# Four graph layers in one kernel: another order of loads in two passes, and another layout of the edge attributes in the preparation

### What is the reference?

```python
def _edge_weights(edge_attr, w1, b1, w2, b2):      # edge_attr: 100000 x 48
    h = jax.nn.relu(edge_attr @ w1 + b1)           # 48 -> 48
    return h @ w2 + b2                             # 48 -> 320
...
w = _edge_weights(edge_attr, fc0_w1, fc0_b1, fc0_w2, fc0_b2)
wa = w[:, :NS * NS].reshape(E, NS, NS)
wb = w[:, NS * NS:].reshape(E, NS, NV)
x = node_attr[dst]
msg_s = jnp.einsum('ei,eij->ej', x, wa) * inv
msg_v = jnp.einsum('ei,eij,ec->ejc', x, wb, sh1) * inv
msg = jnp.concatenate([msg_s, msg_v.reshape(E, NV * 3)], axis=-1)
out = _seg_mean(msg, src, N)                       # first tensor pass
...
w = _edge_weights(edge_attr, fc1_w1, fc1_b1, fc1_w2, fc1_b2)
s = s0[dst]
v = v0[dst]
...                                                # second tensor pass, again a mean over src
```

### What does the change do?

In the tensor passes the loads of `turned` and of `hidden` become two functions, and the queue issues `turned` of the next group ahead of `hidden` of the present one. In the preparation the 48 attributes of tiles 0 to 3 of a group go to partitions 0 to 47 and those of tiles 4 to 7 to partitions 64 to 111 of one PSUM bank, one bank for each buffer, by products with the identity in place of transposes. The copy from PSUM then takes 112 partitions x 512 in place of 48 x 1024. The first layer has its weights loaded twice, at partitions 0 and 64, and its two products read one range of partitions each. `hidden` is filled with ones once more after the preparation, since the copy now also writes rows 48 to 63.

```diff
-        wfc1 = sb("wfc1", [D48, 2 * D48])
+        wfc1 = sb("wfc1", [EP, 2 * D48])
...
-            load(wfc1[:, :], fcw1)
+            for v in range(2):
+                load(wfc1[HALF * v:HALF * v + D48, :], fcw1)
...
-                with sp.Fori(0, SSTEPS) as i:
-                    for s in range(2):
-                        if name in ("ten1", "ten2"):
-                            n = 0 if name == "ten1" else 1
-                            sp.wait_ge(q.weights_ready, 4 * earlier[name] + 8 * i + 4 * s + 4)
-                            sp.sem_inc(loads_begun, 1)
-                            for v in range(2):
-                                sp.dma_start(
-                                    hidden[HALF * v:HALF * v + D48, s, 0:G // 2 * EP].rearrange("p (u e) -> p u e", e=EP),
-                                    hidden_of[n * D48:(n + 1) * D48, wide_group(2 * i + s)].rearrange(
-                                        "p (u v e) -> p u v e", v=2, e=EP)[:, :, v, :]).then_inc(q.hidden_in[s], 16)
-                        sp.wait_ge(q.found, earlier[name] + 2 * i + s + 1)
-                        sp.sem_inc(loads_begun, 1)
-                        sp.dma_start(turned[:, s, :], of[:, wide_group(2 * i + s)]).then_inc(q.turned_in[s], 16)
...
+                def turned_load(i, s):
+                    sp.wait_ge(q.found, earlier[name] + 2 * i + s + 1)
+                    sp.sem_inc(loads_begun, 1)
+                    sp.dma_start(turned[:, s, :], of[:, wide_group(2 * i + s)]).then_inc(q.turned_in[s], 16)
+
+                def hidden_load(i, s):
+                    n = 0 if name == "ten1" else 1
+                    sp.wait_ge(q.weights_ready, 4 * earlier[name] + 8 * i + 4 * s + 4)
+                    sp.sem_inc(loads_begun, 1)
+                    for v in range(2):
+                        sp.dma_start(
+                            hidden[HALF * v:HALF * v + D48, s, 0:G // 2 * EP].rearrange("p (u e) -> p u e", e=EP),
+                            hidden_of[n * D48:(n + 1) * D48, wide_group(2 * i + s)].rearrange(
+                                "p (u v e) -> p u v e", v=2, e=EP)[:, :, v, :]).then_inc(q.hidden_in[s], 16)
+
+                if name in ("ten1", "ten2"):
+                    turned_load(0, 0)
+                    with sp.Fori(0, SSTEPS - 1) as i:
+                        turned_load(i, 1)
+                        hidden_load(i, 0)
+                        turned_load(i + 1, 0)
+                        hidden_load(i, 1)
+                    turned_load(SSTEPS - 1, 1)
+                    hidden_load(SSTEPS - 1, 0)
+                    hidden_load(SSTEPS - 1, 1)
...
             def ea_part(i, s):
                 act.wait_ge(prep_turned, 2 * i + s + 3)
                 act.wait_ge(hidden_made, 2 * i + s + 1)
-                A.copy(ea_t[0:D48, s, :], banks(0, 2)[0:D48, :]).then_inc(ea_copied, 1)
+                A.copy(ea_t[0:HALF + D48, s, 0:512], bank(s)[0:HALF + D48, :]).then_inc(ea_copied, 1)
...
                 for j in range(G):
-                    last = M.transpose(banks(0, 2)[0:D48, j * EP:(j + 1) * EP], cell[:, s, j, CELL - D48:CELL],
-                                       ident[:, :])
+                    last = M.matmul(bank(s)[HALF * (j // 4):HALF * (j // 4) + D48, j % 4 * EP:(j % 4 + 1) * EP],
+                                    cell[:, s, j, CELL - D48:CELL], ident[:, :], start=True, stop=True)
...
             def hidden_part(i, s):
-                pe.wait_ge(ea_copied, 2 * i + s + 2)
+                pe.wait_ge(ea_copied, 2 * i + s + 3)
                 pe.wait_ge(hidden_kept, 2 * i + s + 1)
                 for h in range(2):
-                    last = M.matmul(bank(2 + h)[0:2 * D48, :], wfc1[:, :], ea_t[0:D48, s, h * 512:(h + 1) * 512],
+                    rows = slice(HALF * h, HALF * h + D48)
+                    last = M.matmul(bank(2 + h)[0:2 * D48, :], wfc1[rows, :], ea_t[rows, s, 0:512],
                                     start=True, stop=True)
...
-            pe.sem_inc(ea_copied, 1)
+            pe.sem_inc(ea_copied, 2)
...
+            link(V.memset(hidden[:, :, 0:G // 2 * EP], 1.0))
```

More of the change, by code:

```diff
@@ L302, in gnn_kernel @@
         earlier_dma = {name: 16 * SSTEPS * (0 if name == "gcn2" else turn) for name, turn in turn_of.items()}
-        N_LOADS = 1 + 2 + len(brow) + 1 + 4 + KB * 5
+        N_LOADS = 1 + 2 + len(brow) + 2 + 4 + KB * 5
         EDGE_LOADS = ((src_i, src), (dst_i, dst), (w_in, eweight), (type_i, etype))
@@ new lines, in _ @@
+                if name in ("ten1", "ten2"):
[8 more added lines that the diff above has]
+                    hidden_load(SSTEPS - 1, 1)
+                else:
+                    with sp.Fori(0, SSTEPS) as i:
+                        for s in range(2):
+                            turned_load(i, s)
+                            if name == "edge":
+                                sp.wait_ge(q.found_taken, earlier[name] + 2 * i + s + 1)
+                                sp.sem_inc(loads_begun, 1)
+                                sp.dma_start(ring_ea9[:, s, :, 1:ND8 + 1],
+                                             by_tile[:, group_of(2 * i + s), NM:NM + ND8]).then_inc(q.ea_in[s], 16)
```

### What did one profiled run look like?

One profiled execution on the slowest core, in us unless ns is written; L12 is line 12 of the kernel. 1 busy time (PEld: TensorE's weight loads), 2 busy tenths in 40 slices (PEclk: granted clock), 3 DMA queues, 4 the chain that ended last, 5 costly groups with the idle time before them and its releaser, 6 DMA issues. The chain is left out here.

```text
span 7822.4 us, 160548 instructions
## 1 busy us (share of the span) xinstructions
PE 5480.3 (70%) x42188; PEld 3545.8 (45%) x42189; DVE 5130.1 (66%) x8797; ACT 3328.8 (43%) x8343; POOL 2598.3 (33%) x3632
## 2 busy tenths in 40 slices
PE   4444447999666666777677777777767777757776
PEld 1222223444344444555455544544445555545555
DVE  8666664333787676555555557777777778765555
ACT  0333333333111112666566654444434444436665
POOL 1777773000233332111111114444433333321111
PEclk9767666665555555555555556566667777766666
DMA  4111114655443221111111111111111111112221
GB/s 177 48 48 48 48 48 127 192 186 183 128 123 112 60 63 43 42 41 40 32 42 41 41 39 52 50 51 52 52 40 45 45 45 45 45 33 44 44 44 39
DMA packets 482696, 522.81 MB, mean 67 GB/s; under 512 B 173225, under 2 KB 264487, under 8 KB 482664
## 3 DMA queue, kind: packets, MB, share of 16 engines
q1 hardware_dynamic: 425448, 418.83, 19.0%
q10 hardware_dynamic: 32128, 77.83, 2.8%
q0 software_dynamic: 25088, 25.74, 1.0%
HBM read 356.63 MB, written 165.58 MB: 67 GB/s over the span
## 5 line engine op out<-in xcount | busy, mean ns | idle before, releaser
L948 PE MATMUL ps<-parts,turned 128*128 x16992 | 1730.8, 265 | 917.9 <-DMA turned<-turned_dst 536.5
L948 PEld LDWEIGHTS ps<-parts,turned 128*128 128x128 bf16 x16992 | 1398.6, 116 | 1418.9 <-issue 1190.8
L614 ACT ACTIVATE od<-iota,lo_ring 128x128 bf16<-128x128 f32 x4720 | 1443.2, 388 | 1387.3 <-PE ps L969 483.7
L536 POOL TENSOR_TENSOR rest<-message,pieces 128x128 f32<-128x128 f32 (+1 forms) x826 | 517.3, 626 | 2593.2 <-ACT pieces L689 2593.2
L531 POOL TENSOR_TENSOR prod<-prod 128x640 f32<-128x640 f32 x472 | 689.9, 1462 | 1285.4 <-DVE prod L1521 1285.4
L979 PE MATMUL ps<-spr,od 128*128 128x240 bf16 x3776 | 820.4, 397 | 247.9 <-issue 194.0
L990 PE MATMUL ps<-wfc,hidden 49*128 49x320 f32 x3776 | 949.2, 640 | 38.4 <-DVE prod L1521 36.1
L499 POOL DMA_INDIRECT sorted_cells<-cell,row_at x784 | 824.1, 1051 | 398.4 <-issue 247.0
L1521 DVE TENSOR_TENSOR prod<-ps,chosen 128x640 f32<-128x640 f32 x944 | 750.8, 822 | 125.0 <-PE ps L990 74.6
L1464 DVE TENSOR_TENSOR prod<-ps,region 128x1024 f32<-128x1024 f32 x236 | 289.1, 1225 | 662.8 <-PE ps L948 662.8
L1474 DVE TENSOR_TENSOR spr<-pieces,region 128x1920 bf16<-128x1920 bf16 x590 | 680.0, 1153 | 13.3 <-POOL pieces L541 11.9
(11 more groups left out here) (241 smaller groups left out, 6731.8 us busy)
## 6 DMA issues: line engine op xcount, KB each, us to landing
turned<-turned_src SPq DMA_DIRECT2D x472, 256.0 KB, 2.7
lo_wide<-lo_rows SPq DMA_DIRECT2D x236, 256.0 KB, 3.9
turned<-turned_dst SPq DMA_DIRECT2D x236, 256.0 KB, 2.8
hidden_all<-prod ACTq DMA_DIRECT2D x118, 384.0 KB, 4.1
hidden<-hidden_all SPq DMA_DIRECT2D x472, 96.0 KB, 2.3
sorted_cells<-blank ACTq DMA_DIRECT2D x2, 15104.0 KB, 72.9
cell<-sorted_cells SPq DMA_DIRECT2D x118, 256.0 KB, 4.1
turned_dst<-turned SPq DMA_DIRECT2D x118, 256.0 KB, 4.1
```

The costliest lines, as they stand in the source:

```text
L536: T.tensor_tensor(rest[:, s, :, 0:width], message[:, s, :, 0:width], pieces[:, s, :, 0:width], ALU.subtract).then_inc(q.rest_ready, 1)
L614: last = A.activation(to[:, j, :], iota[:, 0:EP], ACT.Abs, bias=lo(j), scale=-1.0)
L948: last = M.matmul(o, lhs, view[:, part, bass.ds(of[j] * width, width)], start=part == 0, stop=part == PARTS - 1)
```

### How long did it take before?

| what | value |
|---|---|
| time, median of 3 runs (lowest to highest) | 7825.45 us (7820.18 to 7832.01) |
| profiled execution: its own time, its span | 7824.25 us, 7822.4 us |
| busy share of the span: TensorE, VectorE, ScalarE, GpSimd | 70%, 66%, 43%, 33% |

### What was expected?

VectorE was taken to set the pace in the tensor passes, TensorE in the preparation; some 260 us back in the former and the latter within 40 us of before gave 7570 us, in 7450 to 7705 us.

### What happened to the run time?

Faster: a run takes 6.5% less time than it did.

The changed kernel takes 7315.67 us, median of 4 runs (7314.95 to 7316.26), against 7822.82 us before in the same comparison: a ratio of 0.9352, 95% interval 0.9336 to 0.9368, or 507 us less. The span of the profiled execution went from 7822.4 to 7312.8 us.

| stage | before, us | after, us | difference |
|---|---|---|---|
| preparation | 750.0 | 675.3 | -74.7 |
| both tensor passes | 2320.2 | 1888.8 | -431.4 |
| all else | 4752.2 | 4748.7 | -3.5 |

What follows compares the result with a forecast made beforehand.

Steps and rivals of the forecast that it cites:

- the wait that the new order removes: Tensor passes: TensorE's gather stands 1.81 us for the one-hot matrix transfer, VectorE behind it; this wait should vanish.
- the 260 us of the tensor passes: Tensor passes: about two thirds of VectorE's 395 us of waiting (320.4 behind the gather, 74.6 behind weight products) come back.
- the nothing of the preparation: Preparation: first layer 1.7 us less, turning over 1.7 us more per group; the stage stays within 40 us of before.
- TensorE would come near: Tensor passes: at the lower clock level a group costs TensorE twice 2.50 us of weights and 1.90 us of gather, more in ten2.
- the 1.7 us that the first layer gains in each group: Preparation: the first layer's two products overlap on two row ranges, 2.0 us in place of 3.73 for 1024 columns.
- products that cost twice a transpose: Preparation: a float32 product costs 3.6 ns a column, a transpose 1.9; turning over 1024 columns goes from 1.91 to 3.6 us.

### Why was the prediction wrong?

The forecast was 7570 us, 253 us less than before; measured were 7315.67 us, 507 us less. The direction was right, and so was the wait that the new order removes. Two terms of the sum were too small, the 260 us of the tensor passes (431 us came) and the nothing of the preparation (75 us came). In both, TensorE was priced at the lower of its two clock levels (1.2 and 2.4 GHz), and neither stage stayed there; in the preparation the new layout shortened the turning over as well, which the sum did not have.

**The main cause** of the shorter time is the order of loads. Before, the load of a group's one-hot matrix stood in the queue behind the load of hidden values, which itself waited for weight products; the gather then waited for that transfer, and VectorE for the gather. In the tensor passes the queue waited 1844 us for weight products and 11 us for gathers. With the new order alone, the old preparation kept, the tensor passes went from 2320.2 to 1893.9 us and the kernel took 7412.6 us, against 7816.9 us before. The new preparation alone, with the old order, took 7743.4 us. The prediction named this wait and this path, and that held: TensorE's waits for the transfer of that matrix, 536.5 us before, are gone.

**What failed first:** of the 395 us that VectorE waited for TensorE, two thirds, some 260 us, were to come back, because with the waits gone TensorE would come near and hold VectorE up at its lower clock level. It did not: VectorE's wait for TensorE before picking out the gathered row and before the product with the weights fell from 395.0 to 13.1 us. VectorE's busy time fell by 47 us besides, a gain that the sum did not have; of this 27 us are shorter instructions (the product with the weights went from 822 to 813 ns), and the rest is more overlap of one instruction with the next. The granted clock of these passes rose from 0.66 to 0.79, and the profile's records of the weight products shortened from 640 to 568 ns on average, so TensorE did not stay at the level at which the prediction priced it.

The price itself was not absurd. These rows of before are a group of the first tensor pass at the lower level:

```profile
5416.91 1.90 PE L948 MATMUL ps<-parts,turned 128*128 x24 [1.05 <-DMA turned<-turned_dst]
...
5418.74 2.51 PE L990 MATMUL ps<-wfc,hidden 49*128 49x320 f32 x8
...
5421.18 0.82 PE L964 MATMUL ps<-pieces,od 128*128 128x28 bf16 x24
...
5421.93 2.50 PE L990 MATMUL ps<-wfc,hidden 49*128 49x320 f32 x8
```

From its first start to its last end TensorE needs 7.5 us, and for such a group of the second pass 9.0 us (5772.81 to 5781.83). A group now takes 7.3 and 8.2 us, which is VectorE's pace. An estimate from these figures: at the lower level throughout, TensorE would have set the pace, and (0.2 + 0.8) us on 118 groups, about 120 of the 431 us, would have been lost. No run holds the clock down with the waits gone, so this stays an estimate. That TensorE now has room, at the clock that it is then granted (0.82), was shown by repeating 4 to 8 products of the gather in each group, priced at 60 to 110 us if TensorE were on the path: the kernel took 7327.2 us, 12 us more.

What the engine did before the clock rose is plain in the traces: it stood still in each group for a transfer, 536.5 us over 236 groups or 2.3 us in each, and then no longer did. The Trainium skill, "TensorE: Matmul & The Clock Gate", section "HAM oscillation — how this bites in real kernels", describes a kernel with waits for transfers between batches of products, after which the next batch starts at the lower rate. The trace agrees in direction: without the waits, 0.66 became 0.79. That the waits alone held the clock down was not tested apart from the new order.

**What failed second:** the preparation was to stay within 40 us of before, as the 1.7 us that the first layer gains in each group would be eaten by products that cost twice a transpose. It became 75 us shorter. At the lower level of the clock the first layer on two row ranges took 2.02 us, as priced (2.0 us). Turning over 1024 columns took 3.65 us there in the old layout, as priced (3.6 us), but 2.83 us in the new one, where the products go to two ranges of output partitions. And the stage did not stay at that level. With only the transposes replaced by products, in the old layout, the clock of this stage went from 0.61 to 0.85, though TensorE was no busier (91% of the stage against 94%). In groups at the upper level turning over took 1.95 us, and the unchanged first layer 1.95 us in place of 3.73. So the gain on the first layer and the other products was more than what turning over cost, and the stage lost 22 us (741.5 to 719.2). The first layer on two row ranges, 1.10 us at the higher clock, and the layout that goes with it gave the rest, 52 us more (719.2 to 667.4 by the same measure).

There the gain ends. TensorE's busy time in the stage fell by 196 us (704.2 to 508.7), but its waits for the transfer of the sorted cells grew by 115 us (40 to 155), so a faster TensorE would meet the transfers. The clock rose here although these waits grew, so in this stage waits for that transfer are not what had kept it low. The load of the cells stands behind another load in the queue once more: the queue waits 401 us in this stage for a store on which that other load depends, and 0.2 us for the buffer of the cells to come free. The load of cells issued at 1702.64 us, for example, had had its buffer free since 1698.80 us. Whether another order helps here as well was not tried.

The Trainium skill, "TensorE: Matmul & The Clock Gate", section "Part 4: PE-mode transpose", says that the full clock does not engage for products in transpose mode, which do not count as work of the engine in the same way. The trace agrees in the main, here for float32: the stage stood at 0.61 with transposes and at 0.85 without. It does not agree throughout, as single groups of transposes also ran at the upper level (8 of them in 1.04 us, from 1969.31 us on, in place of 1.91 us). What the run cannot part is the mode from the doubled array time, since both change with the one line. The new layout with transposes was not tried.

### What carries over to other kernels?

Look at what stands ahead of a load in its queue: a load that is ready early is worth nothing behind one whose wait ends late, and issuing it one place sooner was worth 5% here with no instruction saved. Before pricing TensorE's work, look at the granted clock of that stage and ask what goes with it: here it rose from 0.61 to 0.85 when a run of transposes went, and from 0.66 to 0.79 when a wait in every group went, and the gain came on every product, also on those that the change didn't touch. A price taken at one level of the clock is good for that level alone. Then find the next limit, VectorE at 94 to 97% in one stage and the transfers in the other, since the gain ends there.

### What did the runs show of the hardware?

- Replacing float32 transposes by products with the identity, at twice the array time, made a stage shorter (741.5 to 719.2 us): granted clock 0.61 to 0.85 and, in groups at the upper level, 1024 columns turned over in 1.95 us in place of 1.91 us, and two unchanged products beside it halved, 3.73 to 1.95 us. At one level of the clock the products cost about twice the transposes: 3.65 against 1.91 us at the lower, 1.95 against 1.04 us at the upper.
- Two float32 products on rows 0 to 47 and 64 to 111 overlap almost fully: 1.10 us for both, where the same columns one after the other took 1.95 us, both at the upper level.
- The eight turning products took 1.55 us when four went to the lower and four to the upper output partitions, and 1.95 us when all went to the lower ones, both seen in groups at the upper level; at the lower level it was 2.83 us against 3.65 us. What makes up the 0.4 us was not tested.
- Two of VectorE's instructions became 1 to 2% shorter when TensorE no longer waited (822 to 813 ns, 486 to 476 ns for the same shapes). The cause was not tested.
